# A wait per batch in the dispatch of the capped experts

### What does this kernel compute?

```python
C = int(math.ceil(CF * T / E))                     # 1.25 * 2048 / 32 = 80
topk_idx, topk_w = _router(x, router_w, e_bias)    # 4 of 32 experts
...
Xp = x[slots_token].reshape(E, C, d)
G = jnp.einsum('ecd,edi->eci', Xp, W_gate)
U = jnp.einsum('ecd,edi->eci', Xp, W_up)
Y = jnp.einsum('eci,eid->ecd', jax.nn.silu(G) * U, W_down)
Yf = Y.reshape(EC, d) * slots_w[:, None]
out = jnp.zeros((T, d), x.dtype).at[slots_token].add(Yf)
shared = jax.nn.silu(x @ shared_gate.T) * (x @ shared_up.T) @ shared_down.T
return (out + shared).reshape(b, s, d)
```

### Which lines change?

GpSimd waits after each batch until all transfers issued so far have landed. The semaphore `sent` counts 16 per landed transfer. The wait is only in the dispatch that has a shared expert beside it (four transfers per batch); the wait after the loop stays as it was.

```diff
             for b in range(B):
                 for k in range(K):
                     nc.gpsimd.indirect_dma_start(packed, bass.IndirectOffsetOnAxis(ap=rows[:, b, k:k + 1], axis=0),
                                                  xall[:, b, :], None, bounds_check=bound, oob_is_err=False).then_inc(sent, 16)
+                if shared:
+                    pool.wait_ge(sent, 16 * K * (b + 1))
             pool.wait_ge(sent, 16 * K * B)
```

### Where does the old version spend its time?

One profiled execution on the slowest core, in us unless ns is written; L12 is line 12 of the kernel. 1 busy time (PEld: TensorE's weight loads), 2 busy tenths in 40 slices (PEclk: granted clock), 3 DMA queues, 4 the chain that ended last, 5 costly groups with the idle time before them and its releaser, 6 DMA issues. The chain is left out here.

```text
span 3578.2 us, 58665 instructions
## 1 busy us (share of the span) xinstructions
PE 3162.2 (88%) x20968; PEld 2608.1 (73%) x20968; DVE 2125.7 (59%) x3614; ACT 1213.9 (34%) x2825; POOL 1436.9 (40%) x1457
## 2 busy tenths in 40 slices
PE   7999999999889998499986999599999999459992
PEld 5888878878667776278774777488888888249892
DVE  4666565576557876411165676566676677335556
ACT  2333333333245444101102333244444444124440
POOL 3454444344322221150073222355555556154545
PEclk9999999999989999699998999799999999779996
DMA  4011013022110011408684111411101000066665
GB/s 168 18 29 36 0 37 113 0 65 64 52 61 26 26 29 43 170 21 298 225 213 123 39 38 36 144 35 31 35 22 36 12 22 10 34 223 223 238 225 156
DMA packets 129140, 301.96 MB, mean 84 GB/s; under 512 B 18601, under 2 KB 30633, under 8 KB 126466
## 3 DMA queue, kind: packets, MB, share of 16 engines
q1 hardware_dynamic: 111938, 263.14, 21.9%
q0 software_dynamic: 15360, 36.25, 4.0%
q10 hardware_dynamic: 1728, 1.07, 0.1%
HBM read 236.90 MB, written 77.60 MB: 88 GB/s over the span
## 5 line engine op out<-in xcount | busy, mean ns | idle before, releaser
L377 POOL TENSOR_TENSOR a_sq<-a_tq,a_sinq 128x256 f32<-128x256 f32 x128 | 149.9, 1190 | 356.2 <-DVE a_tq L448 356.2
L377 POOL TENSOR_TENSOR a_sk<-a_tk,a_sink 128x256 f32<-128x256 f32 x128 | 123.8, 986 | 90.0 <-DVE a_tk L448 90.0
L1605 POOL DMA_INDIRECT packed<-moe_xall,moe_rows x96 | 94.0, 979 | 158.8 <-issue 109.2
L390 POOL TENSOR_TENSOR e_sk<-e_tk 128x512 f32<-128x512 f32 x64 | 66.7, 1042 | 210.4 <-DVE e_tk L475 210.4
L343 ACT COPY a_probT<-bank 128x512 f32<-128x512 f32 x64 | 37.6, 587 | 327.4 <-PE bank L653 327.4
L950 POOL TENSOR_TENSOR d_prob<-d_prob,d_nmax 128x1024 f32<-128x1024 f32 x32 | 64.0, 1999 | 198.4 <-DVE d_nmax L1043 198.4
L335 ACT ACTIVATE e_prob<-bank,e_nb,e_rq 128x128 f32<-128x128 f32 x256 | 113.9, 456 | 82.2 <-DVE e_nb L540 82.2
L330 ACT ACTIVATE a_sm<-a_sm,a_nmax 128x128 f32<-128x128 f32 x256 | 99.8, 391 | 121.6 <-DVE a_nmax L535 121.6
L1907 POOL TENSOR_TENSOR n_wu_lo<-n_wu,n_wu_hi 128x1408 fp32r<-128x1408 f32 x24 | 77.4, 3223 | 124.2 <-DVE n_wu_hi L1948 124.2
L470 DVE TENSOR_TENSOR a_kr<-a_kr,a_sk 128x512 f32<-128x512 f32 x64 | 66.3, 1037 | 89.0 <-POOL a_sk L377 89.0
L81 PE MATMUL bank<-a_wq_hi,a_x_lo 128*128 128x512 f32 x256 | 107.2, 419 | 6.3 <-DVE a_wq_lo L211 6.2
(11 more groups left out here) (500 smaller groups left out, 10554.5 us busy)
## 6 DMA issues: line engine op xcount, KB each, us to landing
n_wg<-in_f_wg SPq DMA_DIRECT2D x24, 704.0 KB, 4.6
n_wu<-in_f_wu SPq DMA_DIRECT2D x24, 704.0 KB, 6.0
cw_wg<-in_c_wg SPq DMA_DIRECT2D x32, 512.0 KB, 5.1
cw_wu<-in_c_wu SPq DMA_DIRECT2D x32, 512.0 KB, 6.0
cw_wd<-in_c_wd SPq DMA_DIRECT2D x32, 512.0 KB, 7.9
packed<-all_zero SPq DMA_DIRECT2D x32, 384.0 KB, 4.2
n_xe<-packed SPq DMA_DIRECT2D x48, 256.0 KB, 2.8
n_wd<-in_f_wd SPq DMA_DIRECT2D x24, 512.0 KB, 6.7
```

The source lines that it names most:

```text
L377: step = nc.gpsimd.tensor_tensor(o, i, s, ALU.mult)
L390: nc.gpsimd.tensor_tensor(sk[:], tk[:], tk[:], ALU.mult).then_inc(g_k, 1)
L1605: nc.gpsimd.indirect_dma_start(packed, bass.IndirectOffsetOnAxis(ap=rows[:, b, k:k + 1], axis=0), xall[:, b, :], None, bounds_check=bound, ...
```

### What were the times without the change?

| | |
|---|---|
| Time, median of 3 runs | 3587.15 us (3579.12 to 3592.88) |
| Profiled execution | 3579.95 us, span 3578.2 us |
| PE busy | 3162.2 us (88%) |
| DVE busy | 2125.7 us (59%) |
| POOL busy | 1436.9 us (40%) |
| ACT busy | 1213.9 us (34%) |
| Scattered transfers at L1605 | 96 issues, 94.0 us busy, 979 ns each |
| Mean granted TensorE clock | 0.947 of full speed |

### What did the forecast say?

The prediction took TensorE to end the first dispatch's stage, with GpSimd having 12.2 us of slack. Between 23 us (35 - 12) and 53 us (65 - 12), with some 5 us for early landings, it took 33 us: 3620 us, range 3602 to 3643.

### What happened to the run time?

The kernel now needs 0.68% more time.

The changed kernel takes 3609.67 us (median of 10 runs, 3606.77 to 3612.78), the kernel before 3583.75 us in the same comparison. The ratio is 1.0068, with a 95% interval of 1.0058 to 1.0078: slower by 0.68%, about 24 us (21 to 28). The profiled executions have spans of 3578.2 us before and 3606.8 us after.

The account below looks back on a forecast made before the run.

Parts of the forecast that it names:

- That TensorE ended the stage before, and that its lead is paid first: First dispatch: TensorE's side ends at 1597.42 us, GpSimd's last issue at 1582.54 us; waits use up GpSimd's slack before delaying the stage.
- The size of the slack: First dispatch: GpSimd, through at 1585.20 us (2.66 us after its last issue), could lose 12.2 us without delaying the stage.
- The cost of one wait: Each of 15 new waits in the first dispatch costs 2.66 less 0.30 us of gap, 2.36 us; fifteen cost 35 us.
- The early waits: A few early batches of the first dispatch land late beside the weight loads, which could add some 5 us.
- The upper side: Read from the other dispatch: 4.6 us per landing, so fifteen waits of 4.3 us give 65 - 12 = 53 us.
- The lower sum: Fifteen waits of 2.36 us in the first dispatch, 35 us, less 12 us of slack: 23 us come through.
- The strongest way to no slowdown: Landing overlaps most of the issue; waits cost about 0.8 us, fifteen fit 12 us of slack, time stays 3588 us; within 0.5%: 0.14.

### Why was the prediction right in its direction, and where its sizes were off?

**The cause.** The kernel got slower by 0.68% because GpSimd sat idle until a batch's fourth transfer had landed, and 0.78 us more until its next issue ran, before it went on with the next batch. The fifteen new gaps sum to 38.7 us, 34.2 us more than the issue gaps that were there. GpSimd had 8.3 us to spare beside TensorE, so 25.9 us should come through; from the first scattered transfer to the experts' first load the trace shows 123.41 us where it was 97.58 us, 25.8 us more. With the wait moved back by one batch, so that four issues (5.1 us) cover landing and restart, the kernel took 3586.16 us against 3589.46 us for the kernel before (ratio 0.9996): same transfers, a wait per batch, no loss. So it is the idle time that costs, and not the wait itself.

**That TensorE ended the stage before, and that its lead is paid first: right.** With four of the fifteen waits kept, GpSimd lost 6.5 us and the stage stayed at 97.7 us; with eight it lost 13.5 us and the stage was 102.6 us, 5.1 us longer.

**The size of the slack: off.** The prediction let GpSimd be through 2.66 us after its last issue and found 12.2 us of slack. In the trace the landing takes only 1.15 us of that, but it left out the drain that GpSimd's sequencer runs at the end of a block, 5.28 us here, so GpSimd is through 6.6 us after its last issue. It reached the barrier at 1589.2 us and TensorE's side at 1597.5 us, 8.3 us. The run with eight waits gives 8.4 us, and the stage without the shared expert was shorter by 8.2 us.

**The cost of one wait: off.** It was taken from a gather of the last combine, 2.66 us from the issue's end to the VectorE instruction, 2.36 us net. That gather reads from DRAM, and its own row has 3.6 us from issue to landing; the scatter here writes to DRAM and takes 2.1 us. The steady gap, from the sixth wait on, is 1.87 to 1.98 us, 1.6 to 1.7 us net: 1.1 to 1.2 us from the issue's end to the landing, then 0.78 us until the next issue, less 0.30 us. The Trainium skill, DMA: Bandwidth & Descriptors, section "Anatomy of one DMA — SWDGE (gpsimd) path", states for a transfer that GpSimd issues a fixed cost of about 2.0 us, most of it for the receipt of the write at the target, and adds the time of the bytes, by its fit up to 0.6 us for these 128 rows of 2 KB (an estimate from the page). The trace shows less than that sum, 2.1 us at the median of this dispatch from the start of the issue to the landing, data included; no run here splits it into its parts.

**The early waits: right in kind, too small in size.** Some 5 us were allowed for landings beside the weight loads. The first wait was 8.65 us; with the shared expert's loads and products taken away it was 2.54 us. All fifteen waits at the steady 1.64 us net would have cost 24.6 us; the first five, longer than that, bring it to 34.2 us, 9.6 us more. This is about what 15 x 2.36 = 35 us had said with no early waits in it: that agreement is luck, as one error covered another.

**The upper side: misread.** The prediction read 4.6 us between the last issue and the next stage in the second layer's dispatch, and took it as a possible price of every wait. 2.66 us of it is the drain, which comes once per block; the last landing takes 1.8 us there. This reading pulled the forecast up to 33 us, where the stage grew by 25.8 us. Another 3.4 us of the distance between the 3620 us predicted and the 3609.67 us measured is the base, 3587.15 us for the kernel before where ten runs give 3583.75 us. The lower sum, 23 us net, was closer, but by errors that cancel: the steady waits 10.8 us too dear, the early ones 9.6 us left out, the slack 3.8 us too large.

**The strongest way to no slowdown** had a wait cost 0.8 us, as the landing overlaps most of the issue itself. Its premise holds: 2.13 us from the start of the issue to the landing, less 0.97 us of issue and 0.30 us of gap, leave 0.85 us. What it lacked are the 0.78 us from the landing to the next issue. Fifteen waits of 0.85 us, 13 us, would have let only some 4 us through, the early ones aside.

TensorE's clock plays a small part at most. TensorE stood idle for 29.3 us instead of 4.1 us before the experts; the granted clock was 0.50 in the next 20 us, which is its lower level of 1.2 GHz, where before it was 0.58. The shift of 26.4 us at the experts' first load has grown to 27.6 us when the combine begins, which fits a slower start. But at the first weight load of the next layer the shift is 26.2 us, so a lasting cost is not shown.

### What carries over to other kernels?

Wait for a transfer's landing only where something needs it, or one group late, so that the next issues cover it: the same number of waits then cost nothing here. A wait that is not yet met costs more than the landing, here 0.78 us more, since the sequencer, which otherwise works ahead, goes on only then. To find how much an engine can lose, read when its sequencer reaches the barrier, with its drain, and not when its last busy row ends. And a cost that comes only past a slack is not in proportion: four waits were free, eight cost 5 us, fifteen 26 us.

### What did the runs show of the hardware that was not expected?

GpSimd's drain at the end of a block takes time for each transfer that GpSimd issued in it, even when all have landed. In the dispatch it was 5.28 us after 64 transfers, and 2.66 us with half of them left out; 2.61 us for 32 more is 0.082 us each. There the last landing was 0.2 us before the drain. The two combines of the kernel before show the same step of 2.61 us, 3.29 us for the 32 gathers of the second layer and 5.90 us for the 64 of the first, with the last landing about 5 us before the drain (sequencer rows at line 2038, ns min/median/max):

```profile
L2038 POOLq DRAIN  x2: 3285/4592/5898, 1908.2 to 3573.6; - x2
```

It is off the critical path where another engine ends the block, and on it in the second layer's dispatch and in the changed kernel.

GpSimd's next issue runs 0.78 us after the landing it waited for, in all fifteen gaps of the changed kernel and in all fifteen of a kernel with the same waits but without the shared expert beside them, whether the landing took 1.1 us or 7.9 us from the end of the issue.

The waits also shorten from batch to batch, without the shared expert from 2.54 us to 1.9 us over some ten batches. This belongs to the transfers and not to the waiting: without the shared expert the fifth transfer takes 2.47 us from issue to landing both with the waits and without them, and the last 2.12 and 2.13 us. Why the early ones take longer is open. The fifth wait of the changed kernel lasted 3.64 us because its transfer took 3.83 us, where the same one took 2.30 us in the kernel before. Single transfers that take about 1 us longer than their neighbours stand in the kernel before too (four of 2.8 to 3.2 us behind the first ten), and none behind the first ten takes over 2.6 us without the shared expert; what delays them is open.
